# Query product over high and low input in 512 columns, last value product and signed product in finer pieces, new order of steps

### What is the reference?

```python
q = (layernorm(x) @ wq)            # 32 heads, rotary positions
k, v = ctx @ wk, ctx @ wv          # 8 heads, each used by 4 query heads
scores = (rope(q) @ rope(k).T) / sqrt(128)
attn = softmax(scores + mask) @ v
x = x + tanh(g_xattn) * (attn @ wo)
xf = layernorm(x)
routing = softmax(xf @ gate_w.T)   # 8 experts
in_scale, out_scale = routing @ in_channel_scale, routing @ out_channel_scale
x = x + tanh(g_ffn) * ((xf * in_scale) @ sign(weight).T * out_scale + bias)
```

### Which lines change?

- The high and low parts of x stand side by side (`x_parts`), and the high part of a weight block multiplies both in one matmul of 512 columns; the low part of the weight multiplies the high part of x in one of 256. A PSUM bank then holds two sums of one half of a pair. ScalarE copies the second (`query_low`), VectorE adds both into SBUF (`add_query_parts`), and the rotation reads that sum, for which there are two buffers.
- Each half c of a pair now has one PSUM bank, where before each pair had one of two banks.
- The last value product of a token tile is done by output halves (`E` is the second), and the sum with x, the moments and the bias are done by halves too.
- The signed product takes the high and the low part of its input in steps of their own, and the last output half of the last tile is computed, scaled and stored in two pieces of 256 columns.
- The order of steps is new.

```diff
@@ -53,13 +53,13 @@
 
 
 ORDER_OF_WORK = """
-    W0.9 X0 X1 W2.3 W3.5 k0 H0.0 H0.1 H1.0 H1.1 H2.0 q0.0 J q0.1 q1.0 B k1 q1.1 q2.0 q2.1 q3.0 q3.1 q4.0 q4.1 k2 k3 k4 k5 k6 k7 q5.0 KF q5.1
-    v0 v1 S0 v2 v3 S1 U0 q6.0 q6.1 q7.0 q7.1 T0 q8.0 q8.1 q9.0 U1 S2 v4 v5 v6 v7 q9.1 S3 VF T1 q10.0 U2 q10.1 q11.0 T2 q11.1 q12.0 U3 q12.1
-    q13.0 T3 S4 o0.0 o0.1 o1.0 q13.1 S5 o1.1 U4 q14.0 q14.1 o2.0 T4 q15.0 U5 o2.1 S6 q15.1 T5 o3.0 o3.1 o4.0 PV0.0 U6 PV0.1 PV0.2 o4.1 o5.0
-    o5.1 T6 o6.0 S7 o6.1 o7.0 U7 PV0.3 PV0.4 o7.1 o8.0 o8.1 T7 o9.0 o9.1 o10.0 PV1.0 PV1.1 PV1.2 o10.1 o11.0 o11.1 PV0.5 PV1.3 o12.0 o12.1
-    o13.0 PV1.4 PV1.5 o13.1 o14.0 o14.1 PV1.6 PV1.7 s0 PV1.8 o15.0 o15.1 PV1.9 PV1.10 PV0.6 PV0.7 PV0.8 PV0.9 PV0.10 PV0.11 PV0.12 s1 PV0.13
-    PV0.14 PV1.11 s2 PV0.15 PV1.12 PV1.13 PV1.14 Y0 PV1.15 L0 s3 G0 W4.9 R0 Y1 I0 W5.14 L1 s4 O0 s5 s6 F0.0.0 G1 F0.0.1 R1 F0.1.0 I1 s7
-    F0.1.1 O1 F1.0.0 F1.0.1 F1.1.0 F1.1.1
+    W0.6 W2.3 X0 X1 W3.5 k0 H0.0 H0.1 H1.0 H1.1 H2.0 q0.0 J q0.1 q1.0 q1.1 B k1 q2.0 q2.1 q3.0 q3.1 q4.0 q4.1 k2 k3 k4 k5 k6 k7 q5.0 KF q5.1
+    q6.0 v0 v1 S0 v2 v3 U0 q6.1 q7.0 q7.1 q8.0 S1 q8.1 v4 S2 T0 q9.0 U1 q9.1 q10.0 S3 v5 T1 q10.1 q11.0 U2 q11.1 q12.0 T2 v6 S4 v7 U3 q12.1
+    VF q13.0 q13.1 o0.0 o0.1 o1.0 T3 S5 o1.1 q14.0 U4 q14.1 q15.0 T4 o2.0 o2.1 S6 o3.0 o3.1 U5 q15.1 o4.0 o4.1 PV0.0 o5.0 o5.1 T5 PV0.1 o6.0
+    S7 o6.1 U6 o7.0 o7.1 PV0.2 PV0.3 PV0.4 T6 o8.0 o8.1 U7 o9.0 o9.1 PV0.5 PV0.6 T7 o10.0 PV0.7 PV1.0 PV1.1 PV1.2 PV0.8 PV1.3 PV1.4 PV1.5
+    PV1.6 PV1.7 o10.1 o11.0 o11.1 PV0.9 o12.0 o12.1 o13.0 o13.1 o14.0 PV0.10 o14.1 o15.0 o15.1 PV0.11 PV0.12 PV0.13 PV0.14 PV0.15 E0 PV1.8
+    PV1.9 PV1.10 Y0 PV1.11 L0 PV1.12 G0 PV1.13 PV1.14 R0 PV1.15 E1 I0 O0 W4.13 W5.1 s0 s1 s2 Y1 s3 s4 F0.0.0 F0.0.1 L1 F0.0.2 G1 F0.0.3
+    F0.1.0 R1 F0.1.1 I1 F0.1.2 F0.1.3 O1 s5 F1.0.0 F1.0.1 F1.0.2 F1.0.3 F1.1.0 F1.1.1 F1.1.2 F1.1.3 s6 s7
 """
 
 
...
@@ -78,10 +78,11 @@
 SPLIT_AT = {step: n for n, step in enumerate(SPLITS)}
 
 
-PE_US = {"W": 0.107, "X": 0.9, "B": 0.5, "H": 0.44, "J": 1.31, "q": 2.62, "k": 0.79, "v": 0.79, "KF": 1.75, "VF": 0.9, "S": 0.8, "U": 0.45, "T": 0.45, "o": 0.79, "s": 0.0, "PV": 1.28,
-         "Y": 0.9, "L": 0.45, "G": 0.2, "R": 0.15, "I": 0.85, "O": 0.6, "F": 1.71}
+PE_US = {"W": 0.107, "X": 0.9, "B": 0.5, "H": 0.44, "J": 1.31, "q": 2.57, "k": 0.79, "v": 0.79, "KF": 1.75, "VF": 0.9, "S": 0.8, "U": 0.45, "T": 0.45, "o": 0.79, "s": 0.0, "PV": 1.28, "E": 0.64,
+         "Y": 0.9, "L": 0.45, "G": 0.2, "R": 0.15, "I": 0.85, "O": 0.6, "F": 0.855}
 CONTEXT_BEFORE, TABLES_BEFORE, SMALL_BEFORE = ("k", 0), 6, 20
 EARLY = SPLITS[:2]
+OUT_COLS = [[(0, CW), (CW, D)], [(0, CW), (CW, CW + CW // 2), (CW + CW // 2, D)]]
 X_BEFORE = {("o", PAIRS - 1, 0): 0, ("s", 0): 1}
 NARROW, NARROW_US = ("k", "v", "o", "S"), 0.09
 PATIENCE_US = 0.13
...
@@ -383,13 +398,15 @@
 
     queries = ExitStack()
     w_hi, w_lo = (sb(name, [P, SPLIT, WIDTH], F32R, queries) for name in ("w_hi", "w_lo"))
-    x_hi, x_lo = (sb(name, [P, KT, T], F32R, queries) for name in ("x_hi", "x_lo"))
+    x_parts = sb("x_parts", [P, KT, 2, T], F32R, queries)
+    x_hi, x_lo = x_parts[:, :, 0, :], x_parts[:, :, 1, :]
     keys = sb("keys", [P, HKV, 2, SK], stack=queries)
     turned = sb("turned", [P, Q_BUFS, 2, T], stack=queries)
     by_sin = sb("by_sin", [P, 2, T], stack=queries)
     context = sb("context", [P, KT, SK], stack=queries)
     scores_t = sb("scores_t", [P, 2, T], stack=queries)
     probs = sb("probs", [P, NT, 4, SK], stack=queries)
+    q_lo, *q_sum = (sb(name, [P, 2, T], stack=queries) for name in ("q_lo", "q_sum0", "q_sum1"))
     queries.close()
 
     w_sign = sb("w_sign", [P, KT, D], F32R)
...
@@ -413,7 +430,7 @@
     score_banks = ctx.enter_context(nc.psum_tensor("score_banks", [P, 2, CW], F32))
     banks = banks[:4] + [score_banks[:, i] for i in range(2)] + banks[4:]
     sum_scratch = [banks[t][:] for t in range(NT)]
-    q_ps = [banks[i][:].rearrange("p (c t) -> p c t", c=2) for i in (0, 1)]
+    q_ps = [banks[i][:].rearrange("p (h t) -> p h t", h=2) for i in (0, 1)]
     k_turned_ps = [banks[2], banks[3]]
     s_ps, ut_ps = score_banks[:, :, 0:T], banks[7][:].rearrange("p (i t) -> p i t", i=2)
     rstd_ps = banks[7][:, 0:T]
...
@@ -427,6 +444,7 @@
     rt_ps = [acc_ps[t][1][:, 0:P] for t in range(NT)]
     f_ps = acc_ps
     in_ps, os_ps = [banks[6], banks[7]], [banks[2], banks[3]]
+    out_ps = [[f_ps[0][0][:], f_ps[0][1][:]], [f_ps[1][0][:], f_ps[1][1][:, 0:CW // 2], banks[6][:, 0:CW // 2]]]
 
     ident_in = sem("ident_in")
     tables_in = sem("tables_in")
...
@@ -592,19 +612,13 @@
         sp.wait_ge(sign_ready, KT)
         sp.dma_start(bias, a["bias"]).then_inc(bias_in, 16)
         for t in range(NT):
-            for n in range(NH):
+            for n, (start, end) in enumerate(OUT_COLS[t]):
                 sp.wait_ge(y_ready[t], n + 1)
-                sp.dma_start(out[tile_cols(t), n * CW:(n + 1) * CW], y[t][:, n * CW:(n + 1) * CW]).then_inc(y_stored, 16)
-        sp.wait_ge(y_stored, 16 * NT * NH)
+                sp.dma_start(out[tile_cols(t), start:end], y[t][:, start:end]).then_inc(y_stored, 16)
+        sp.wait_ge(y_stored, 16 * sum(len(pieces) for pieces in OUT_COLS))
 
     @block.tensor
     def _(pe):
-        def three(acc, hi, lo, rhs_hi, rhs_lo, first, last):
-
-            pe.matmul(acc, hi, rhs_hi, start=first, stop=False)
-            pe.matmul(acc, hi, rhs_lo, start=False, stop=False)
-            return pe.matmul(acc, lo, rhs_hi, start=False, stop=last)
-
         def turn_rows(t):
 
             for k in range(KT):
...
@@ -649,7 +663,11 @@
         def query_products(p, c, rows_of_w):
             hi, lo = (split_of(w, ("q", p, c)).rearrange("p (k n) -> p k n", n=P) for w in (w_hi, w_lo))
             for k in rows_of_w:
-                last = three(q_ps[p % 2][:, c, :], hi[:, k, :], lo[:, k, :], x_hi[:, k, :], x_lo[:, k, :], k == 0, k == KT - 1)
+                if k < KT - 1:
+                    pe.matmul(q_ps[c], hi[:, k, :], x_parts[:, k], start=k == 0, stop=False)
+                last = pe.matmul(q_ps[c][:, 0, :], lo[:, k, :], x_hi[:, k, :], start=False, stop=False)
+            if KT - 1 in rows_of_w:
+                last = pe.matmul(q_ps[c], hi[:, KT - 1, :], x_parts[:, KT - 1], start=False, stop=True)
             return last
 
         def queries(p, c):
...
@@ -658,9 +676,8 @@
                 first_passes(2, 1).then_inc(half_done, 1)
                 return
             wait_half(("q", p, c))
-            if c == 0:
-
-                wait(pe, rope_read, p - 1)
+
+            wait(pe, q_sum_ready, 2 * p + c - 1)
             query_products(p, c, range(KT // 2 if (p, c) == (0, 1) else 0, KT)).then_inc(half_done, 1)
 
         def context_product(step):
...
@@ -754,20 +771,34 @@
             if p == 0:
                 if t == 0:
 
-                    pe.wait_ge(rope_read, PAIRS)
+                    pe.wait_ge(q_sum_ready, 2 * PAIRS)
                 else:
 
                     pe.wait_ge(shifted_ready, GROUPS)
                     pe.wait_ge(pt_lo_ready, GROUPS)
             hi, lo = (part[:, p, tile_cols(t)] for part in (p_hi, p_lo))
+            if p == PAIRS - 1:
+                product_half(t, 0)
+                return
             for n in range(NH):
                 cols = slice(n * CW, (n + 1) * CW)
                 pe.matmul(acc_ps[t][n][:], hi, vw_hi[p % VW_BUFS][:, cols], start=p == 0, stop=False)
                 pe.matmul(acc_ps[t][n][:], hi, vw_lo[p % VW_BUFS][:, cols], start=False, stop=False)
             for n in range(NH):
                 cols = slice(n * CW, (n + 1) * CW)
-                last = pe.matmul(acc_ps[t][n][:], lo, vw_hi[p % VW_BUFS][:, cols], start=False, stop=p == PAIRS - 1)
+                last = pe.matmul(acc_ps[t][n][:], lo, vw_hi[p % VW_BUFS][:, cols], start=False, stop=False)
             last.then_inc(pv_done[t], 1)
+
+        def product_half(t, n):
+
+            p, cols = PAIRS - 1, slice(n * CW, (n + 1) * CW)
+            hi, lo = (part[:, p, tile_cols(t)] for part in (p_hi, p_lo))
+            pe.matmul(acc_ps[t][n][:], hi, vw_hi[p % VW_BUFS][:, cols], start=False, stop=False)
+            pe.matmul(acc_ps[t][n][:], hi, vw_lo[p % VW_BUFS][:, cols], start=False, stop=False)
+            pe.matmul(acc_ps[t][n][:], lo, vw_hi[p % VW_BUFS][:, cols], start=False, stop=True).then_inc(pv_done[t], 1)
+
+        def last_product(t):
+            product_half(t, 1)
 
         def turn_x1(t):
             for k in range(KT):
...
@@ -829,15 +860,22 @@
             if t == 0 and n == 0 and j == 0:
                 pe.wait_ge(sign_ready, KT)
             if n == 0:
-                pe.wait_ge(xs_hi_ready, 2 * t + j + 1)
-                pe.wait_ge(xs_lo_ready, 2 * t + j + 1)
+                pe.wait_ge(xs_lo_ready if j % 2 else xs_hi_ready, 2 * t + j // 2 + 1)
 
             pe.wait_ge(r_lo_ready, t + 1)
-            cols = slice(n * CW, (n + 1) * CW)
-            for k in range(4 * j, 4 * j + 4):
```

(139 more changed lines are left out.)

17 lines of the change are left out of this document (10 added, 7 removed).

### Where does the old version spend its time?

The page is one execution under the profiler, slowest core; times in us unless marked ns, Lnnn a source line. Parts: engine busy times, 40 slices in busy tenths (PEclk is TensorE's granted clock), DMA queues, the critical chain, the costliest instruction groups (busy, mean ns, idle before and its releaser), DMA issues.

```text
span 246.4 us, 4620 instructions; the slowest of 8 cores (244.5 to 246.4 us)
## 1 busy us (share of the span) xinstructions
PE 231.7 (94%) x1554; PEld 178.3 (72%) x1554; DVE 165.6 (67%) x273; ACT 86.1 (35%) x124; POOL 6.2 (3%) x11
## 2 busy tenths in 40 slices
PE   0799999999999999999999999999999999979991
PEld 0689899675799958999578754536546788767880
DVE  0696996529998687999989887867342111787762
ACT  2473531213544234444431134345346250024310
POOL 0004000000000000000000000020000000000000
PEclk9999999999999999999999999999999999999998
DMA  5899999499998169980498866999999220000112
GB/s 131 248 350 305 343 339 311 115 275 300 338 317 309 63 170 262 313 259 24 141 254 263 279 186 188 286 299 314 327 333 343 102 72 16 0 0 4 43 43 86
DMA packets 15638, 51.42 MB, mean 209 GB/s; under 512 B 2128, under 2 KB 2640, under 8 KB 15568
## 3 DMA queue, kind: packets, MB, share of 16 engines
q1 hardware_dynamic: 15472, 51.07, 66.0%
q10 hardware_dynamic: 144, 0.07, 0.2%
HBM read 50.08 MB, written 1.05 MB: 208 GB/s over the span
## 4 chain that ended last, share of the span: by engine, by line
PE 93%; DMA 3%; DVE 2%; issue 1%; DVEq 0%
PE bank L604 12%; PE bank L606 12%; PE bank L605 12%; PE bank L746 12%; PE bank L679 6%; PE score_banks L714 3%; PE score_banks L765 3%; PE bank L765 3%; PE score_banks L766 3%; PE score_banks L769 3%; PE bank L766 3%; PE bank L769 3%; DMA ident<-in_ident 3%; PE bank L847 2%; PE bank L838 2%; PE bank L732 2%
## 5 line engine op out<-in xcount | busy, mean ns | idle before, releaser
L604 PE MATMUL bank<-x_hi,w_hi 128*128 128x256 f32 x248 | 71.4, 288 | 0.0
L606 PE MATMUL bank<-x_hi,w_lo 128*128 128x256 f32 x248 | 70.1, 283 | 0.0
L605 PE MATMUL bank<-x_lo,w_hi 128*128 128x256 f32 x248 | 70.1, 283 | 0.0
L867 ACT CAST w_hi<-w_raw 128x1024 fp32r<-128x1024 f32 (+1 forms) x32 | 32.7, 1021 | 51.1 <-DMA w_raw<-in_weights 25.9
L604 PEld LDWEIGHTS bank<-x_hi,w_hi 128*128 128x128 f32 x248 | 47.5, 191 | 3.6 <-issue 3.6
L605 PEld LDWEIGHTS bank<-x_lo,w_hi 128*128 128x128 f32 x248 | 47.5, 192 | 0.0
L606 PEld LDWEIGHTS bank<-x_hi,w_lo 128*128 128x128 f32 x248 | 47.5, 191 | 0.0
L1015 DVE TENSOR_TENSOR w_lo<-w_raw,w_hi 128x1024 fp32r<-128x1024 f32 (+1 forms) x32 | 37.4, 1185 | 0.0
L1142 DVE TENSOR_TENSOR vw_lo<-bank,vw_hi 128x512 fp32r<-128x512 f32 x32 | 21.7, 688 | 21.3 <-ACT vw_hi L925 20.9
L746 PE MATMUL bank<-w_raw,values 128*64 128x512 f32 x128 | 30.6, 603 | 0.0
L925 ACT CAST vw_hi<-bank 128x512 fp32r<-128x512 f32 x32 | 18.6, 586 | 33.7 <-PE bank L746 22.7
(11 more groups left out here) (142 smaller groups left out, 286.9 us busy)
## 6 DMA issues: line engine op xcount, KB each, us to landing
w_raw<-in_weights SPq DMA_DIRECT2D x86, 512.0 KB, 7.9
rows<-in_x SPq DMA_DIRECT2D x2, 512.0 KB, 7.3
w_raw<-in_weights SPq DMA_DIRECT2D x4, 256.0 KB, 9.5
x<-in_x SPq DMA_DIRECT2D x2, 512.0 KB, 8.5
out_y<-w_raw SPq DMA_DIRECT2D x4, 256.0 KB, 2.0
w_raw<-in_bias SPq DMA_DIRECT2D x1, 512.0 KB, 3.4
rows<-in_scales SPq DMA_DIRECT2D x1, 384.0 KB, 10.1
context<-in_ctx_t SPq DMA_DIRECT2D x1, 256.0 KB, 9.2
```

What stands on the lines that cost most here:

```text
L604: pe.matmul(acc, hi, rhs_hi, start=first, stop=False)
L605: pe.matmul(acc, hi, rhs_lo, start=False, stop=False)
L606: return pe.matmul(acc, lo, rhs_hi, start=False, stop=last)
L867: nc.scalar.copy(split_of(w_hi, step)[:, cols], raw_of(step)[:, cols]).then_inc(act_high, 1)
```

### What were the times without the change?

| what | value |
|---|---|
| time, median of 3 (lowest to highest) | 249.15 us (247.98 to 249.53) |
| profiled execution, its own time | 247.92 us |
| its span on the slowest core | 246.4 us |
| spans of the 8 cores | 244.5 to 246.4 us |
| TensorE matmuls busy | 231.7 us, 94% |
| VectorE busy | 165.6 us, 67% |
| ScalarE busy | 86.1 us, 35% |
| read from HBM | 50.08 MB |
| chain that ended last | TensorE 93%, DMA 3%, VectorE 2% |

### Did it help?

The edit saved 1.5% of the run time.

| what | before | changed |
|---|---|---|
| time, median of 3 (lowest to highest) | 249.15 us (247.98 to 249.53) | 244.68 us (244.18 to 245.51) |
| ratio, 95% interval | | 0.9849 (0.9812 to 0.9885) |
| profiled execution, its own time | 247.92 us | 244.68 us |
| its span on the slowest core | 246.4 us | 242.8 us |
| VectorE busy | 165.6 us | 175.8 us |

The change made the kernel faster by 1.5%, about 4.5 us by the medians, and 3.6 us shorter in the profiled spans.

A forecast was written before the change was run, and what follows sets the result against it. TensorE was taken to set the time where the change acts. 249.15 - 3 (query product) - 3.5 (tail order) - 0.5 (finer last piece) + 2 (stalls) = 244.2 us, range 240.5 to 249.0.

The forecast's parts named there:

- The query product: Query stage: blocks of one 512- and one 256-column matmul save about 0.012 us each, about 3 us in all.
- The single bank for each half: Query sums: one bank for each half lets TensorE outrun a late VectorE; 2 us of new stalls allowed.
- The tail: After the last value products: tile 0's transposes, logits and routing move between them, cutting 9.0 us to 5, gaining about 3.5.
- the finer last piece: End of kernel: the 0.76 us pass behind the last product and the sum after it are halved, leaving 0.5 us gain.
- The rival: Query halves: VectorE near saturation stalls TensorE 0.4 us at each of 31, 12 us, about 254 us; slower by over 1%: 0.13.

### Why was the prediction right, and where its steps missed?

**The outcome.** The forecast was 244.2 us, and 244.68 us was measured. The main cause of the gain is the order of the steps in the tail: 3.8 us of the gain lie there. While the last value products run, TensorE already turns tile 0 and makes its logits and routing. So only 3.8 us, not 9.0, lie between the last value product and the first product with the signs. With the tail alone put back in the old order, and 11 more filler transposes that hold the clock, the kernel took 249.34 and 248.67 us, about 4.3 us more than the changed one. The second cause is the query product, but only together with its order: with the old product put back in the new order, and the row scales spread early enough for it, the kernel took 248.08 us, ratio 0.9975 (0.9945 to 1.0006) to before, against 0.9849, so the product is worth about 3.1 us there. In the old order it made the kernel 2.2 us slower.

The traces tell more than the times, as each can be cut at one point: where TensorE has done eleven of tile 1's sixteen value products. The table is from one execution of each kernel. It gives the us from TensorE's first instruction to that point, as the median of the eight cores with lowest and highest, and from there to the end of the last matmul, where the cores of a run agree.

| kernel | ahead of the point | behind it |
|---|---|---|
| before | 200.1 (199.7 to 201.6) | 33.6 |
| before, with the new query product | 203.3 (202.2 to 204.3) | 34.0 |
| changed, with the old query product and early row scales | 203.1 (202.1 to 203.8) | 30.7 |
| changed, with the tail in the old order and more filler | 199.9 (198.8 to 202.2) | 34.2 |
| changed | 199.7 (198.9 to 200.6) | 30.7 |

Ahead of the point, the new product without its order and the new order without the product (but for one step) both lose about 3 us, and the two together win only 0.4. Behind it 2.9 us are won, and after the last matmul another 0.9 (4.1 us to the end of the span, where it was 5.0). That makes 4.2 us in sum, of which 3.8 lie in the tail.

**The query product, forecast at 3 us.** The mechanism holds, the rate was over-sized. A block was forecast to fall from 0.36 us by 0.012, that is 0.096 us in each half. Measured was 2.88 to 2.82 us for a half, 0.06, which makes 1.9 us over 31 halves. The matmuls of 512 columns come every 0.23 to 0.24 us in this mix, where 0.228 was assumed, and over 248 blocks four thousandths of a microsecond in each make one microsecond. Of the rest of the 3.1 us that the product is worth in the new order, 0.7 us are shorter waits: ahead of the tail a core waited 1.6 us in the mean with the old product and 0.9 us with the new one, its first DMA left out. What is then left, 0.5 us, is within the interval. The Trainium skill, in "TensorE: Matmul & The Clock Gate", section "Wait — 56ns, not 53.3ns?", gives N / 2.4 GHz plus about 2.5 ns for a matmul in a stream. By that rule one matmul less in each block would save, as an estimate from the page, 2.5 ns x 248 = 0.6 us. The trace does not agree here: 0.12 us for 256 columns is 13 ns above 256 / 2.4 GHz, not 2.5, and the measured 1.9 us decide.

**The single bank for each half, feared for 2 us of stalls.** The step had each half's query sum, with one bank for each half in place of two buffers of a pair, stall TensorE whenever VectorE is late. It failed in its mechanism. In the changed kernel TensorE never waited for a query sum, although VectorE's work rose from 165.6 to 175.8 us and it was busy for 27.35 of 30 us between 90 and 120 us. Where the order is not made for the sums there is something to the fear: with the new product alone in the old order the kernel took 250.98 us, 2.2 us more than before by the ratio of 1.0088. Its cores waited 0.9 to 1.0 us for query sums and 0.9 us, on the slowest 2.6, for low parts of weights that stood behind other work of VectorE.

**What took its place.** The new order ahead of the tail cost about 3 us, more than the 2 that were allowed for, and for other reasons: with the old product in it, that part took 203.1 us where it was 200.1. The forecast put nothing down for it. That another loss stood where the 2 us were put is luck, and part of why the sum came out so close. On the slowest core of the changed kernel TensorE waited 0.43 us for the second tile of x, 0.65 us for the row scales and 0.75 us for a softmax, where the slowest core before had no wait in these stages; in the mean of the eight cores it was 0.9 us against 0.5. TensorE's steps also change kind more often, 102 times against 95 over the whole kernel, and the first matmul behind such a change stands 0.31 to 0.34 us from the next instead of 0.23. Keys, values, value heads times wo and the transposes of scores and softmax took 1.1 us more in sum on the slowest core for the same work. Which part of the new order costs how much was not isolated by a run, and these readings do not add up to the whole 3 us. The loss is why the sum is 4.5 us and not the 3.1 + 4.3 us that the two undone parts cost.

**The tail, forecast at 3.5 us for the order and 0.5 for the finer last piece.** The order was sized about right. Undoing it cost 3.5 us on TensorE at an even clock (34.2 us against 30.7 in the table), and against the kernel before 2.9 us were won there, after about 0.2 us that the narrow matmuls of the last piece cost. The 4.3 us by the times are those of two executions, without an interval, and do not speak against that. The stretch between the last value product and the signed product was forecast to end up at 5 us and took 3.8, but 1.2 us of it only moved ahead of the last value product. The finer last piece was sized right in its passes (0.49 and 0.43 us where they were 0.76 and 0.69), but with the last output half in one piece the kernel took 244.73 us, ratio 0.9835 (0.9793 to 0.9876), which is not to be told from 244.68. In the traces about 0.3 us is left of it.

**The rival.** VectorE near saturation was to make TensorE wait 0.4 us in each of the 31 halves, 12 us in all. No such wait is in the trace of the changed kernel, on any core. Even in the order not made for it, the waits for VectorE's sums and low parts came to 3.6 us on the slowest core, far from 12 us.

**The parts are not additive.** Putting back the product alone cost 6 us, putting back the tail's order alone 5.8 us, and yet the whole change gave 4.5. In both runs the granted clock fell behind a wait on some of the cores. With the old product and the late row scales, the wait took 2.3 us, and on the slowest core the clock was 0.74 of full from 28 to 32 us and 0.84 from 32 to 36; matmuls of 256 columns came every 0.21 us while it was low and every 0.12 us elsewhere. In the old tail the wait took 1.6 us, and the clock was 0.50 from 220 to 226 us. The same waits left it at 1.00 on four cores of the first run and three of the second, so such a wait does not always lower it. The Trainium skill, in "TensorE: Matmul & The Clock Gate", section "What's actually happening", says that the throttled state is the default and that activity releases it. The traces agree so far as the clock in these two runs fell behind idle time of TensorE and came back while matmuls followed each other without a gap, at 33.3 us in the first.

### What carries over to other kernels?

Where one engine is busy all the time, look for work of the next stage whose inputs are complete early, and lay it between the last products of this stage: the tile that finishes first can have its small serial steps hidden behind the other tile. A cheaper product that hands work to other engines must come with an order made for it, since in the old order it made this kernel 2.2 us slower, and an order made for it can cost most of what the product gives. And when one part is undone to see what it is worth, look at the granted clock and the longest wait of that run, on every core, before the difference is put down to the part.

### What was not expected of the hardware?

A single wait of 2.3 us in the query stage cost clearly more than its length on four of the eight cores. On the slowest TensorE then ran at 1.2 GHz until 33.3 us, some 3.3 us of matmuls at 0.21 us instead of 0.12, which is 1.4 us more. In the tail 11 more transposes that nobody reads, in place of idle time, took nothing from the three cores that had kept their clock, and on the slowest core the stretch from the last value product to the signed product fell from 12.7 to 9.7 us. Whether such a wait lowers the clock differed from core to core in one execution of one program.
